# Softmax attention: masked by zeros set on GpSimd instead of mask products, and score products over all 128 rows of the array

## Chip, cores, metric

The kernel runs on one core of a Trainium2 chip. The metric is the device time of one execution in microseconds, the median of several runs. PE is the matmul engine, PEld its loading of the stationary operand, DVE the vector engine, ACT the scalar engine, POOL GpSimd, SP the engine that issues transfers.

## The reference

Two transformer layers on `x` of (4, 1024, 128): softmax attention, a mixture of experts, a second attention (with feature maps), and a low-rank FFN, each with a layer norm before it and a residual sum. The change lies in the first attention alone:

```python
qvk = (h @ Wqvk).reshape(b, s, 3, H, HD)            # b 4, s 1024, H 16, HD 8
q, v, k = (qvk[:, :, 0], qvk[:, :, 1], qvk[:, :, 2])
scores = jnp.einsum('bshi,bthi->bsth', q, k)
mask = jnp.where(jnp.arange(s)[None, :] > jnp.arange(s)[:, None], -jnp.inf, 0.0)
scores = (scores + mask[None, :, :, None]) / math.sqrt(d)
weights = jax.nn.softmax(scores, axis=2)
wv = jnp.einsum('bsth,bthi->bshi', weights, v).reshape(b, s, d)
return wv @ Wo
```

Query s sees the keys t up to s. The maximum of a query's masked scores is taken off before the exponential.

## The kernel before

**Operands.** Each of q and k (8 numbers a head) is split into three bf16 parts, and the nine pairings of parts lie under each other: `q_stack` and `k_stack` hold 72 rows of data (`KROWS`) per head and position. The 73rd row of `q_stack` is minus the row maximum of a query (`neg_max`, sent there by SP in `send_max`), and that of `k_stack` is ones, so that one product gives the score minus the maximum. SP loads the 72 rows by six transfers a group of heads (`load_stack`), and for the next batch again (`reload`).

**Rounds.** The stage goes through 4 batches of 4 groups (`NG`) of 4 heads (`HG`), in all 16 rounds. A round has twelve tiles (`GROUPS`): a half of 512 queries (`qh`) and a block of 128 keys (`kt`), four blocks for the first half and eight for the second. Eight of the twelve touch the diagonal: the four of the first half and the last four of the second. Their width is 512, 384, 256 and 128 queries. For each tile:

- PE: `scores` (L424) makes the score of each of the four heads in one of three PSUM buffers. On a diagonal tile a second product (L436) adds `mask_kq`, -1e38 above the diagonal, through an identity matrix.
- ACT: an exponential for each head (L517) into `probs`, two buffers by turns. It waits for the weighing of the tile two before (`pv_done`).
- PE: `weigh_group` (L439) multiplies `probs` of the tile before by the values in fp32, four heads side by side in four column strips, into `psO`. It comes after the four scores of the present tile and what stands between them. `v_aug` has a column of ones, which gives the sums of the softmax.
- DVE takes the sums out after each half (`take_sums`), PE turns them (`out`), DVE divides.

**Between the scores** PE carries out items, at most one after each score (`EARLY`), by the plan of `d_items` (L171): the 32 row maxima of the next round (`max_scores` L343: products over 72 rows, a mask product L352, a reduction on DVE L557) in the first nine tiles, with two PSUM buffers `psD`; and in the first three groups of a batch the work that follows the attention of the batch before (`AFTER`: output product, norm, router, top-k, picks) and prepares the next (`BEFORE`: norm, q, k, v). The last round of all has no maxima. Before the first round stand the preparation of batch 0 and its first 32 maxima.

**Setup.** POOL builds the constants (L301 to L324): identity matrices, two masks, and one memset of 9 partitions of `k_stack` from row 64 on (L320). PE begins when it is done (`setup_done` 2). After that POOL has nothing to do until the experts.

## Time and profile before

| | |
|---|---|
| median of 3 runs | 2250.2 us (2246.31 to 2284.75) |
| the profiled execution's own time | 2255.42 us |
| its span | 2253.7 us |
| granted TensorE clock, mean | 0.863 |
| busy PE, DVE, ACT, POOL | 1782.2, 1499.0, 834.9, 448.4 us |
| 512 mask products of the scores (L436) | 114.9 us busy, 234 ns each |
| 768 score products (L433) | 273.3 us busy, 372 ns each |
| 768 exponentials (L517) | 351.6 us busy, 492 ns each |

Busy times of an engine can overlap (PE's products are pipelined, and their ends are modelled). The granted clock is the share of full speed, 2.4 GHz, that PE was given; 0.5 is 1.2 GHz. Times within the execution are counted from its first instruction.

### The profile page before, as it was taken

The page shows a single profiled execution, that of the slowest core. Times are in us where ns is not written, and L with a number is a line of the kernel's source. Part 1 is how long each engine was busy: PE and PEld are TensorE (multiplying, and loading weights), DVE is VectorE, ACT ScalarE, POOL GpSimd, SP SyncE. Part 2 cuts the span into 40 slices and gives each one's busy share as a digit, 9 for nine tenths or more (in the row PEclk, how much of TensorE's full clock was granted, in tenths as well). Part 3 has the DMA queues.
Part 4 walks back from the last instruction along what each step waited for, and adds up shares of the span by engine and source line. Part 5 has one row for each costly group of instructions (what it writes and reads, how often), then busy time and mean ns, then how long its engine had stood idle before and what let it go on. Part 6 is the DMA issues. An engine that isn't in the chain of part 4 may idle for free. (4 is left out here: it accounts for less than half of the span.)

```text
span 2253.7 us, 29112 instructions
## 1 busy us (share of the span) xinstructions
PE 1782.2 (79%) x11589; PEld 1156.7 (51%) x11589; DVE 1499.0 (67%) x2323; ACT 834.9 (37%) x1410; POOL 448.4 (20%) x250
## 2 busy tenths in 40 slices
PE   2788988888788887466349988898888888889777
PEld 1233333343333433255237777777777777777522
DVE  4667667666766662522278888888888888887332
ACT  0154543354445445100134443444444334443212
POOL 4000000000000000156223333333333333332000
PEclk9589977698879779665579999999999999999877
DMA  2515200220211000245200000000000000000000
GB/s 86 117 39 143 56 15 24 57 43 15 67 34 22 15 1 1 73 99 103 75 5 10 10 10 10 10 6 10 10 10 10 10 10 10 6 1 1 4 19 19
DMA packets 91587, 71.44 MB, mean 32 GB/s; under 512 B 26401, under 2 KB 84130, under 8 KB 89154
## 3 DMA queue, kind: packets, MB, share of 16 engines
q1 hardware_dynamic: 85314, 64.40, 10.8%
q0 software_dynamic: 6144, 5.25, 1.5%
q8 instruction: 90, 1.47, 0.3%
q14 instruction: 39, 0.32, 0.0%
HBM read 45.17 MB, written 24.30 MB: 31 GB/s over the span
## 5 line engine op out<-in xcount | busy, mean ns | idle before, releaser
L517 ACT ACTIVATE probs<-psS 128x512 f32<-128x512 f32 (+3 forms) x768 | 351.6, 492 | 415.4 <-PE psS L436 255.6
L557 DVE TENSOR_REDUCE row_max<-psD 128x1 f32<-128x128 f32 (+7 forms) x512 | 370.6, 754 | 185.4 <-PE psD L352 179.7
L1044 POOL TENSOR_TENSOR feat<-feat,den 128x2048 f32<-128x2048 f32 x64 | 231.8, 3622 | 645.1 <-DVE den L1330 645.1
L351 PE MATMUL psD<-k_stack,q_stack 72*128 72x512 bf16 (+3 forms) x768 | 250.9, 385 | 75.6 <-DVE row_max L557 50.4
L433 PE MATMUL psS<-q_stack,k_stack 73*128 73x512 bf16 (+3 forms) x768 | 273.3, 372 | 9.2 <-ACT probs L517 6.6
L1174 PE MATMUL psD<-v,atT 128*128 128x128 f32 x1024 | 193.9, 281 | 49.6 <-DVEq L1322 46.7
L794 POOL DMA_INDIRECT xs<-x_rows,slot_row x32 | 34.2, 1068 | 922.2 <-PEq L835 912.8
L448 PE MATMUL psO<-probs,v_aug 128*32 128x512 f32 (+3 forms) x1536 | 195.7, 587 | 0.0
L1174 PEld LDWEIGHTS psD<-v,atT 128*128 128x128 f32 x1024 | 154.6, 194 | 70.2 <-DVEq L1322 52.5
L1225 ACT ACTIVATE feat<-feat 128x2048 f32<-128x2048 f32 x64 | 122.5, 1913 | 147.2 <-DVEq L1323 146.8
L1177 PE MATMUL psD<-state,qfT 128*128 128x128 f32 x896 | 173.2, 275 | 0.0
L351 PEld LDWEIGHTS psD<-k_stack,q_stack 72*128 72x128 bf16 x768 | 67.7, 108 | 191.5 <-DVE row_max L557 123.2
L433 PEld LDWEIGHTS psS<-q_stack,k_stack 73*128 73x128 bf16 x768 | 81.7, 107 | 153.3 <-ACT probs L517 71.7
L1230 ACT COPY v<-psS 128x512 f32<-128x512 f32 x64 | 37.6, 587 | 318.7 <-PE psS L1133 318.7
L1329 DVE TENSOR_REDUCE den<-feat 128x32 f32<-128x2048 f32 x64 | 146.0, 2282 | 8.4 <-DVE feat L1321 8.4
L1359 DVE TENSOR_TENSOR atT<-psD,upper 128x1024 f32<-128x1024 f32 x64 | 78.4, 1225 | 104.2 <-PE psD L1163 104.2
L1187 PE MATMUL psD<-v,feat 128*128 128x128 f32 x1024 | 127.7, 285 | 15.8 <-DVE yh L1372 15.8
L1126 PE MATMUL psD<-wf,xnT 128*128 128x512 f32 x256 | 127.0, 621 | 15.9 <-DVE state L1384 14.6
L1177 PEld LDWEIGHTS psD<-state,qfT 128*128 128x128 f32 x896 | 136.0, 192 | 0.0
L1187 PEld LDWEIGHTS psD<-v,feat 128*128 128x128 f32 x1024 | 121.9, 199 | 23.0 <-DVE yh L1372 23.0
L1155 PE MATMUL psS<-identF,feat 128*128 128x128 f32 x1024 | 126.1, 282 | 2.9 <-DVE feat L1336 2.9
L352 PE MATMUL psD<-mask_qk,identB 128*128 128x128 bf16 x512 | 127.9, 250 | 0.0
(194 smaller groups left out, 2928.5 us busy)
## 6 DMA issues: line engine op xcount, KB each, us to landing
q_stack<-q_parts SPq DMA_DIRECT2D x48, 192.0 KB
k_stack<-k_parts SPq DMA_DIRECT2D x48, 192.0 KB
y_sums<-xe SPq DMA_DIRECT2D x16, 512.0 KB, 5.6
rows<-y_sums SPq DMA_DIRECT2D x128, 64.0 KB, 1.9
q_parts<-parts SPq DMA_DIRECT2D x4, 768.0 KB, 3.7
k_parts<-parts SPq DMA_DIRECT2D x4, 768.0 KB, 3.5
x_rows<-xe SPq DMA_DIRECT2D x4, 768.0 KB, 3.8
wg<-in_L_ffn_w_gate SPq DMA_DIRECT2D x16, 192.0 KB, 2.7
```

The lines of the kernel that those rows point to most:

```text
L351: nc.tensor.matmul(ps[:, k0:k1], q, k_stack[0:KROWS, hd, k0:k1], start=True, stop=k1 < w)
L352: d_give(nc.tensor.matmul(ps[:, w - P:w], identB[:], mask_qk[:], start=False, stop=True))
L433: last = nc.tensor.matmul(ps[:, 0:w], k_stack[:, hd, kt * P:(kt + 1) * P], q_stack[:, hd, q0:q0 + w], start=True, stop=not diag)
L448: last = nc.tensor.matmul(psO[j * VW:(j + 1) * VW, q0 - qh * HALF:HALF], v_aug[:, kt, g * HG + j, :], probs[:, n % 2, j, 0:w], start=kt == ...
L517: nc.scalar.activation(probs[:, n % 2, j, 0:w], psS[:, (S_.pos - 1) % 3, 0:w], ACT.Exp, scale=SCALE).then_inc(exp_done, 1)
L557: d_done(nc.vector.reduce_max(row_max[:, i:i + 1], ps[:, 0:(qt + 1) * P], AX))
L1044: nc.gpsimd.tensor_tensor(f, f, den[:, t % 2, s].unsqueeze(2).broadcast_to([P, 2 * H1, FD]), ALU.mult).then_inc(scaled, 1)
L1126: last = nc.tensor.matmul(ps[:, n * 512:(n + 1) * 512], xnT[:, (t % 2) * P:(t % 2 + 1) * P], wf[:, s, n * HH:(n + 1) * HH, :].rearrange("p ...
L1174: last = nc.tensor.matmul(ps[:, c:c + P], atT[:, hh, :], wide(v1[:, k], hh), start=True, stop=t == 0)
L1177: last = nc.tensor.matmul(ps[:, c:c + P], qfT[:, hh, :], wide(state[:, k], hh), start=False, stop=True)
L1187: last = nc.tensor.matmul(ps[:, c:c + P], feat[:, k, 1, hh].rearrange("p g f -> p (g f)"), wide(v1[:, k], hh), start=True, stop=True)
L1329: dep(nc.vector.reduce_sum(den[:, k, s], feat[:, k, s].rearrange("p h g f -> p (h g) f"), AX))
```

## The change

- The mask products of the scores go, and `mask_kq`. Instead POOL, for each of the 8 diagonal tiles of the 16 rounds, waits for the tile's four exponentials and sets the first 128 columns of the four heads in `probs` to zero above the diagonal by one `affine_select` of 128 x 4 x 128. PE's weighing of a diagonal tile waits for that (`zeroed`) in place of the exponentials.
- `q_stack` and `k_stack` have 128 rows: 72 of data, 55 of zeros, and row 127 with minus the maximum and the ones. The scores multiply over 128 rows, the products of the row maxima over the first 127. POOL fills rows 64 to 127 of both with zeros in the setup, as fp32 words. The ones of row 127 come by a transfer from a tile of ones, ahead of the first `send_max`, and count in `max_in`.
- The code takes a lag `LAG` between a tile's scores and its weighing as a constant. It is 1, as before, and with it the places of the items and of `take_sums`, and the number of `probs` buffers, come out as they were.

```diff
@@ -59,6 +59,7 @@
     HALF = 512
     NH = S // HALF
     VW = 32
+    LAG = 1
 
     q_parts = nc.dram_tensor("q_parts", (2 * SPLITS - 1, P, S), BF16, kind="Internal").ap()
     k_parts = nc.dram_tensor("k_parts", (SPLITS, P, S), BF16, kind="Internal").ap()
@@ -111,16 +112,16 @@
             rw_sb = sb("rw_sb", [E, D])
             rwT = sb("rwT", [P, E])
             mask_qk = sb("mask_qk", [P, P], BF16)
-            mask_kq = sb("mask_kq", [P, P], BF16)
             rank = sb("rank", [P, HALF])
             spare = sb("spare", [P, 1])
             parts = sb("parts", [P, 2, SPLITS, S], BF16)
             rest = sb("rest", [P, 2, S])
-            q_stack = sb("q_stack", [KROWS + 1, H, S], BF16)
-            k_stack = sb("k_stack", [KROWS + 1, H, S], BF16)
+            q_stack = sb("q_stack", [P, H, S], BF16)
+            k_stack = sb("k_stack", [P, H, S], BF16)
+            ones = sb("ones", [P, P], BF16)
             v_aug = sb("v_aug", [P, NT, H, VW])
             v_next = sb("v_next", [P, NT, D])
-            probs = sb("probs", [P, 2, HG, HALF])
+            probs = sb("probs", [P, LAG + 1, HG, HALF])
             row_max = sb("row_max", [P, HG * NT])
             neg_max = sb("neg_max", [HG * NT, P], BF16)
             o_sb = sb("o_sb", [P, HALF])
@@ -171,9 +173,9 @@
             def d_items(b, first, last, g, n):
 
                 items = []
-                if n == 1 and (g > 0 or not first):
+                if n == LAG and (g > 0 or not first):
                     items.append(("out", b, g - 1, NH - 1) if g > 0 else ("out", b - 1, NG - 1, NH - 1))
-                if n == FILL - 4:
+                if n == FILL - 5 + LAG:
                     items.append(("out", b, g, 0))
                 if g + 1 < NG or not last:
                     b2, g2 = (b, g + 1) if g + 1 < NG else (b + 1, 0)
@@ -230,13 +232,15 @@
 
                     def send_max(b, g):
                         sp.wait_ge(negmax_ready, NG * b + g + 1)
-                        sp.dma_start(q_stack[KROWS:KROWS + 1, g * HG:(g + 1) * HG, :].rearrange("o h t -> o (h t)"),
+                        sp.dma_start(q_stack[P - 1:P, g * HG:(g + 1) * HG, :].rearrange("o h t -> o (h t)"),
                                      neg_max[:]).then_inc(max_in, 16)
 
                     def begin():
                         send_parts(0)
                         for g in range(NG):
                             load_stack(0, g)
+                        sp.wait_ge(setup_done, 2)
+                        sp.dma_start(k_stack[P - 1:P, :, :].rearrange("o h t -> o (h t)"), ones[:]).then_inc(max_in, 16)
                         sp.wait_ge(setup_done, 1)
                         send_max(0, 0)
                         sp.dma_start(x_rows[T:T + CAP], xe[0:CAP, 0, :]).then_inc(zero_out, 16)
@@ -305,27 +309,33 @@
                         done(nc.gpsimd.affine_select(out=m[:], in_=m[:], compare_op=ALU.not_equal, fill=1.0, base=0,
                                                      pattern=[[-1, P]], channel_multiplier=1))
                     done(nc.gpsimd.memset(mask_qk[:], 0.0))
-                    done(nc.gpsimd.memset(mask_kq[:], 0.0))
 
                     done(nc.gpsimd.affine_select(out=mask_qk[:], in_=mask_qk[:], compare_op=ALU.is_ge, fill=MASKED,
                                                  base=0, pattern=[[-1, P]], channel_multiplier=1))
-                    done(nc.gpsimd.affine_select(out=mask_kq[:], in_=mask_kq[:], compare_op=ALU.is_ge, fill=MASKED,
-                                                 base=0, pattern=[[1, P]], channel_multiplier=-1))
                     for m in range(P // E):
                         done(nc.gpsimd.iota(rank[m * E:(m + 1) * E, :], pattern=[[-1, HALF]], base=-m * HALF, channel_multiplier=0,
                                             allow_small_or_imprecise_dtypes=True))
                         done(nc.gpsimd.iota(spare[m * CAP:(m + 1) * CAP, :], pattern=[[0, 1]], base=0, channel_multiplier=1,
                                             allow_small_or_imprecise_dtypes=True))
                     done(nc.gpsimd.memset(first_keys[:], 0.0))
-                    done(nc.gpsimd.memset(k_stack[64:KROWS + 1, :, :], 1.0))
+                    for stack in (q_stack, k_stack):
+                        done(nc.gpsimd.memset(stack[64:P, :, :].rearrange("p h t -> p (h t)").bitcast(F32), 0.0))
+                    done(nc.gpsimd.memset(ones[:], 1.0))
                     done(nc.gpsimd.memset(v_aug[:], 0.0))
                     done(nc.gpsimd.memset(v_aug[:, :, :, HD:HD + 1], 1.0))
                     done(nc.gpsimd.memset(eps_col[:], LN_EPS))
                     pool.sem_inc(setup_done, 1)
+                    for m in range(B * NG * len(GROUPS)):
+                        qh, kt = GROUPS[m % len(GROUPS)]
+                        if kt * P >= qh * HALF:
+                            pool.wait_ge(exp_done, m * HG + HG + 3)
+                            square = probs[:, m % (LAG + 1), :, 0:P]
+                            nc.gpsimd.affine_select(out=square, in_=square, compare_op=ALU.is_ge, fill=0.0, base=0,
+                                                    pattern=[[0, HG], [1, P]], channel_multiplier=-1).then_inc(zeroed, 1)
 
                 @block.tensor
                 def _(pe):
-                    D_, S_ = Tally(), Tally()
+                    D_, S_, zeros = Tally(), Tally(), Tally()
 
                     def d_take():
 
@@ -344,11 +354,11 @@
                         if i == 0:
                             pe.wait_ge(stack_in[g], (b + 1) * (16 * STACK_DMAS))
                         ps = d_take()
-                        q = q_stack[0:KROWS, hd, qt * P:(qt + 1) * P]
+                        q = q_stack[0:P - 1, hd, qt * P:(qt + 1) * P]
                         w = (qt + 1) * P
                         for k0 in range(0, w, 512):
                             k1 = min(w, k0 + 512)
-                            nc.tensor.matmul(ps[:, k0:k1], q, k_stack[0:KROWS, hd, k0:k1], start=True, stop=k1 < w)
+                            nc.tensor.matmul(ps[:, k0:k1], q, k_stack[0:P - 1, hd, k0:k1], start=True, stop=k1 < w)
                         d_give(nc.tensor.matmul(ps[:, w - P:w], identB[:], mask_qk[:], start=False, stop=True))
 
                     def turn(rows):
@@ -429,12 +439,8 @@
                         w = (qh + 1) * HALF - q0
                         pe.wait_ge(exp_done, S_.step())
                         ps = psS[:, (S_.pos - 1) % 3, :]
-                        diag = kt * P >= qh * HALF
-                        last = nc.tensor.matmul(ps[:, 0:w], k_stack[:, hd, kt * P:(kt + 1) * P],
-                                                q_stack[:, hd, q0:q0 + w], start=True, stop=not diag)
-                        if diag:
-                            last = nc.tensor.matmul(ps[:, 0:P], identB[:], mask_kq[:], start=False, stop=True)
-                        last.then_inc(s_full, 1)
+                        nc.tensor.matmul(ps[:, 0:w], k_stack[:, hd, kt * P:(kt + 1) * P],
+                                         q_stack[:, hd, q0:q0 + w], start=True, stop=True).then_inc(s_full, 1)
 
                     def weigh_group(b, g, n):
 
@@ -443,10 +449,13 @@
                         w = (qh + 1) * HALF - q0
                         if kt == 0:
                             pe.wait_ge(o_free, b * (NG * NH) + NH * g + qh + 1)
-                        pe.wait_ge(exp_done, b * S_PER + (g * len(GROUPS) + n) * HG + HG + 3)
+                        if kt * P >= qh * HALF:
+                            pe.wait_ge(zeroed, zeros.step())
+                        else:
+                            pe.wait_ge(exp_done, b * S_PER + (g * len(GROUPS) + n) * HG + HG + 3)
                         for j in range(HG):
                             last = nc.tensor.matmul(psO[j * VW:(j + 1) * VW, q0 - qh * HALF:HALF],
-                                                    v_aug[:, kt, g * HG + j, :], probs[:, n % 2, j, 0:w],
+                                                    v_aug[:, kt, g * HG + j, :], probs[:, n % (LAG + 1), j, 0:w],
                                                     start=kt == 0, stop=q0 + P == (qh + 1) * HALF)
                         last.then_inc(pv_done, 1)
 
@@ -462,25 +471,26 @@
 
                     def batch(b, first, last):
                         for g in range(NG):
-                            pe.wait_ge(max_in, (NG * b + g + 1) * 16)
+                            pe.wait_ge(max_in, (NG * b + g + 2) * 16)
                             for n in range(len(GROUPS)):
                                 items = d_items(b, first, last, g, n)
                                 for j in range(EARLY):
                                     scores(g, n, j)
                                     for it in items[j:j + 1]:
                                         item(*it)
-                                if n > 0:
-                                    weigh_group(b, g, n - 1)
+                                if n >= LAG:
+                                    weigh_group(b, g, n - LAG)
                                 elif g > 0:
-                                    weigh_group(b, g - 1, len(GROUPS) - 1)
+                                    weigh_group(b, g - 1, len(GROUPS) - LAG + n)
                                 elif not first:
-                                    weigh_group(b - 1, NG - 1, len(GROUPS) - 1)
+                                    weigh_group(b - 1, NG - 1, len(GROUPS) - LAG + n)
                                 for j in range(EARLY, HG):
                                     scores(g, n, j)
                                 for it in items[EARLY:]:
                                     item(*it)
                         if last:
-                            weigh_group(b, NG - 1, len(GROUPS) - 1)
+                            for n in range(len(GROUPS) - LAG, len(GROUPS)):
+                                weigh_group(b, NG - 1, n)
                             item("out", b, NG - 1, NH - 1)
                             for kind in POST + LAST:
                                 item(kind, b, 0, 0)
@@ -514,7 +524,7 @@
                                 act.wait_ge(pv_done, b * (NG * len(GROUPS)) + len(GROUPS) * g + n + 1)
                                 for j in range(HG):
                                     act.wait_ge(s_full, S_.step())
-                                    nc.scalar.activation(probs[:, n % 2, j, 0:w], psS[:, (S_.pos - 1) % 3, 0:w], ACT.Exp,
+                                    nc.scalar.activation(probs[:, n % (LAG + 1), j, 0:w], psS[:, (S_.pos - 1) % 3, 0:w], ACT.Exp,
                                                          scale=SCALE).then_inc(exp_done, 1)
                                 for it in d_items(b, first, last, g, n):
                                     item(*it)
...
```

## Rows read from the trace of the kernel before

**Rows 1.** The page, part 2: PE's granted clock in tenths, 40 slices of the span.

```profile
PEclk9589977698879779665579999999999999999877
```

**Rows 2.** Chosen stretches: us, busy PE, PEld, DVE, ACT, POOL, granted clock, DMA share, GB/s.

```profile
94.24:885.86 791.62, 674.62 (x4407) 289.42 (x4407) 518.44 (x954) 372.15 (x791) 0.00 (x0) 0.84 0.16 41
...
115.00:129.00 14.00, 14.00 (x53) 4.94 (x52) 7.09 (x12) 5.83 (x10) 0.00 (x0) 0.50 0.00 0
...
1200.00:1430.00 230.00, 202.63 (x1472) 172.54 (x1471) 192.86 (x231) 96.34 (x124) 82.96 (x39) 0.99 0.03 9
```

**Rows 3.** Groups by line: of PE at 115 to 129 us, and of the page.

```profile
L433 PE MATMUL psS<-q_stack,k_stack 73*128 73x512 bf16 x11 | 6.9, 632 | 0.0
...
L1155 PE MATMUL psS<-identF,feat 128*128 128x128 f32 x1024 | 126.1, 282 | 2.9 <-DVE feat L1336 2.9
```

**Rows 4.** Chosen stretches, around one fall of the clock.

```profile
293.00:296.00 3.00, 0.39 (x4) 0.08 (x2) 2.85 (x16) 0.60 (x1) 0.00 (x0) 0.99 0.01 3
296.00:309.00 13.00, 11.41 (x46) 4.15 (x47) 8.32 (x20) 7.32 (x11) 0.00 (x0) 0.50 0.00 1
```

**Rows 5.** Chosen stretches: three of the sixteen rounds, the third with extra items.

```profile
451.92:489.46 37.54, 33.88 (x270) 14.40 (x266) 25.41 (x39) 21.88 (x48) 0.00 (x0) 1.00 0.16 33
759.28:802.46 43.18, 39.87 (x270) 16.96 (x266) 25.70 (x39) 22.25 (x48) 0.00 (x0) 0.83 0.01 1
142.24:195.76 53.52, 43.38 (x302) 19.37 (x298) 41.98 (x77) 24.96 (x51) 0.00 (x0) 0.94 0.19 53
```

**Rows 6.** Timeline at full clock: start us, us, engine, line, operation.

```profile
696.29 0.22 PE L433 MATMUL psS<-q_stack,k_stack 73*128 73x128 bf16 x1
...
696.35 0.22 PE L436 MATMUL psS<-mask_kq,identB 128*128 128x128 bf16 x1
...
696.41 0.22 PE L433 MATMUL psS<-q_stack,k_stack 73*128 73x128 bf16 x1
```

**Rows 7.** Chosen stretch: the 32 maxima before the first round.

```profile
63.20:94.20 31.00, 22.77 (x81) 7.13 (x81) 23.95 (x33) 0.00 (x0) 0.00 (x0) 0.50 0.51 106
```

**Rows 8.** Timeline of the setup: start us, us, engine, line, operation.

```profile
0.32 0.10 POOL L1556 MEMSET const-float32-0.0<- 128x1 f32 x1 [0.32 <-issue]
...
2.79 0.28 POOL L305 TENSOR_SCALAR_AFFINE_SELECT identF<-identF 128x128 f32<-128x128 f32 x1 [0.24 <-POOL identF L304]
...
7.10 13.74 POOL L320 MEMSET k_stack<- 9x16384 bf16 x1
...
25.07 0.36 PE L457 MATMUL psO<-identF,rw_sb 64*128 64x64 f32 x1 [25.07 <-POOLq L324]
```

**Rows 9.** A timeline, two single lines (ns min/median/max), a transfer (KB, us to landing).

```profile
1302.67 0.35 DVE L1330 RECIPROCAL den<-den 128x32 f32<-128x32 f32 x1
...
1303.10 3.62 POOL L1044 TENSOR_TENSOR feat<-feat,den 128x2048 f32<-128x2048 f32 x1 [11.33 <-DVE den L1330]
...
L1033 POOL TENSOR_TENSOR rows<-rows x32: 453/1391/1397, 1096.7 to 2002.2; 128x128 f32<-128x128 f32 x32
...
L702 DVE COPY w_dh<-Wqvk_sb x2: 9505/9566/9628, 11.3 to 11.5; 128x128 f32<-128x128 f32 x2
...
q_stack<-neg_max SPq DMA_DIRECT2D x16, 8.0 KB, 1.8
```

**Rows 10.** Timelines: a diagonal tile's last exponentials, and its weighing, three tiles.

```profile
693.28 0.87 ACT L517 ACTIVATE probs<-psS 128x384 f32<-128x384 f32 x2
...
695.38 0.85 PE L448 MATMUL psO<-probs,v_aug 128*32 128x384 f32 x8
...
696.88 0.60 ACT L517 ACTIVATE probs<-psS 128x128 f32<-128x128 f32 x2
...
699.39 0.42 PE L448 MATMUL psO<-probs,v_aug 128*32 128x128 f32 x8
...
665.25 0.49 ACT L517 ACTIVATE probs<-psS 128x384 f32<-128x384 f32 x1 [0.19 <-PE psS L436]
...
669.94 0.85 PE L448 MATMUL psO<-probs,v_aug 128*32 128x384 f32 x8
```

More of the change, by code:

```diff
@@ L151, in build @@
             xe_ready, xe_out, zero_out = sem("xe_ready"), sem("xe_out"), sem("zero_out")
+            zeroed = sem("zeroed")
             keys_ready, keys_moved = sem("keys_ready"), sem("keys_moved")
@@ L336, in d_give @@
                         ins.then_inc(d_full, 1)
-                    pe.sem_inc(pv_done, 2)
+                    pe.sem_inc(pv_done, LAG + 1)
                     pe_in = Tally()
@@ L722, in batch @@
                                     item(*it)
-                                if n == 0 and g > 0:
+                                if n == LAG - 1 and g > 0:
                                     take_sums(b, g - 1, len(GROUPS) - 1).then_inc(o_free, 1)
-                                elif n == 0 and not first:
+                                elif n == LAG - 1 and not first:
                                     take_sums(b - 1, NG - 1, len(GROUPS) - 1)
                                     take_values()
-                                if n == HALF // P:
-                                    take_sums(b, g, n - 1).then_inc(o_free, 1)
+                                if n == HALF // P + LAG - 1:
+                                    take_sums(b, g, n - LAG).then_inc(o_free, 1)
                                 for it in items[EARLY:]:
```

2 lines of the change are left out of this document (1 added, 1 removed).

## The prediction

> **What bounds the kernel now.** I begin with the page's row of PE's granted clock in 40 slices [rows 1]. The attention before the experts fills slices 2 to 16, where the clock wanders between 0.5 and 0.9; from slice 21 on it stands at 0.9 or more. The change touches the first stretch alone. Next, the busy time in chosen stretches. The sixteen rounds (four batches, four groups of heads) take 791.62 us, with PE busy 674.62, DVE 518.44, ACT 372.15 and POOL nothing, at a mean clock of 0.84 [rows 2]. With two levels, 1.2 and 2.4 GHz, that is 2 x 0.16 x 791.62 = 253 us at the lower one. PE is the bound, and its clock decides by how much.
>
> The reader should then compare three stretches [rows 2]. From 115 to 129 us PE is busy for all 14.00 us, and the clock is 0.50. In the second attention, from 1200 to 1430 us, PE is busy 88% of the time at 0.99. So it is not busy time that the first lacks. What runs there most are score products over 73 rows of the array [rows 3], with their like over 72 for the row maxima; the later stage works over all 128. The clock falls where PE stands: it is busy 0.39 of 3 us at 293 to 296, waiting for DVE, and the next 13 us run at 0.50 with PE busy 11.41 [rows 4]. So a short stand costs a long slow stretch, as long as narrow products follow it.
>
> **What a slow microsecond costs.** Rounds without extra items for the batches beside them do equal work. One takes 37.54 us at clock 1.00 (a second is equal to it), another 43.18 at 0.83 [rows 5]: 5.64 us more for 2 x 0.17 x 43.18 = 14.7 us at the lower level, 0.38 us for each. Three quarters of the loss hide behind DVE and ACT.
>
> **The change, part by part.**
>
> Score products over 128 rows. 768 score products go from 73 to 128 rows and the 768 pieces for the row maxima from 72 to 127. Their columns stay, and a product's duration here goes with columns: a 73-row piece of 128 columns and a 128-row mask product both take 0.22 us [rows 6]. The direct cost is nothing. What may change is the clock, since the array then works in all its rows, as in the stage that stands at 0.99. Rounds without items should then stay at the full level, as two do already. Those with items (nine of them: DVE then also does norms, top-k and picks) still make PE stand. The best of them today is at 0.94 over 53.52 us [rows 5], 6.4 us at the lower level; I let each keep 8, together 72. Saved: (253 - 72) x 0.38 = 69 us. Ends: nothing if padding does not count, 96 if all comes back. I take a value near the upper end, because the dense 128-row stage is the nearest row for what PE will then be doing. Whether zeros count as data no row settles; in the later stage 1024 transposes multiply by an identity matrix, 127 zeros in 128 [rows 3], and the clock stays up there.
>
> The Trainium skill, page "TensorE: Matmul & The Clock Gate", Part 1, says that the gate is set by how busy the PE has been recently. By that rule the stretch at 115 us would be at 2.4 GHz; the trace disagrees (busy 14.00 of 14.00 at 0.50). By that rule the padding gives 0 instead of 69 us, and the sum would lose its largest term; that is the first rival.
>
> Mask products. 512 of them go. One occupies PE for 0.06 us at the full level (from its start at 696.35 to the next score product at 696.41 [rows 6]), so for 0.12 at half the clock. Together that is 31 or 61 us of PE. Not all lies on the path: in rounds with items PE also waits for DVE, and in the three tiles at a round's end PE and ACT take turns. There a tile gains twice 0.06, as its score is ready earlier and the weighing follows earlier. I take two thirds of 31: 20 us. Ends 7 (the last round and the round ends alone) and 31.
>
> First products. Before the first round, 63.2 to 94.2 us, 32 maxima run at 0.50 with DVE busy 23.95 of 31 us [rows 7]. DVE bounds them, so at most 7 us go, at least 0. I take 3.
>
> The select. Each of 128 diagonal tiles gets one select of 128 x 512 on POOL, idle in this stage. The nearest rows are a select of 128 x 128 at 0.28 us and a memset of one element at 0.10 [rows 8]: 1.45 ns an element, so 0.84 us. It stands between the last exponential and the weighing. A hop from another engine to POOL is 0.08 us (1303.02 to 1303.10 [rows 9]); I take the same on to PE. The path is 1.00 us. Cover: PE puts the next tile's four scores first. The tightest cases are the two tiles before a round's last: exponential done at 694.15, weighing at 695.38, 1.23 us; without two masks 1.11. The round's last tile has 697.48 to 699.39, 1.91 us; the loosest of the eight has 665.74 to 669.94, 4.20 [rows 10]; the other four lie between these two. So the select is just covered. If it cost four times 0.28 = 1.12, the excess of 0.2 us would meet some 40 tiles (two in 15 rounds, all in the last round, which has no maxima): 8 us. At the price ratio that POOL shows for one shape (1391 over 453 ns [rows 9]) it would be 2.6 us, a path of 2.8: 1.7 us at each of the 40 tiles is 68, with the looser ones about 90. I take 4. Behind the wait stand PE's weighing and all later products; ACT waits for the weighing before it overwrites the probabilities, DVE before it takes the sums. After the last tile nothing covers it: 1 us.
>
> POOL and DVE can hold each other up: two copies of 128 x 128 within SBUF took 9.5 us, from 11.3 on, while POOL filled k_stack from 7.10 to 20.84 [rows 8, 9]. In nine rounds 8 selects of 0.84 us, 60 us in all, lie beside DVE work of which some 40% is not row maxima out of PSUM (42 us busy against 25.4 [rows 5]). Ends 0 and 24; I take 5, since few coincide.
>
> Setup. One memset of 13.74 us [rows 8] becomes two of half as many (8,192) wider elements, the same sum; a mask's two instructions go, one fill comes. Zero. The transfer of ones waits for the setup, over at 25.07 us [rows 8], and stands on SP behind the stack loads and ahead of the first row of maxima, for which products run to 94 us [rows 7]. They hide it; without that cover it costs one landing, 1.8 us for the like [rows 9], once. The later moves in the code keep their places at a lag of 1.
>
> **Sum.** -69 - 20 - 3 + 4 + 1 + 5 = -82 us. The profiled execution took 2255.4 us, so 2173; the median is 5 lower, 2250.2, so **2168**.
>
> **Rivals.**
> 1. Padding does not move the clock. For it: a zero is no work. Against it: full busy time at 0.50. Then two thirds of 31 to 61 us remain, less 10 for the select, the tail and DVE: 2219 to 2240. The clock might even sink a little, as the mask products were 128 rows wide. The rule quoted above from the Trainium skill would have it this way.
> 2. All comes back: 96 of clock, 31 of masks, 7 of first products, POOL free: 2116. For it: a few rounds stand at 1.00 already. Against it: the stands for DVE stay.
> 3. The select becomes the path, slower than before. Place: between the last exponential and the weighing of 128 tiles. From the 1.11 us of cover each further microsecond costs 40 us at first, and up to 128 once all eight tiles of a round are uncovered. A path of 2.8 us eats the 92 us of gains, 3.2 us makes the kernel over 2% slower, and four selects at the dear 1.39 us each (5.6 us) would give about 2600. Against it: the 0.28 us row; POOL does nothing else, and DVE mostly reads PSUM.
>
> **Chances.** Forecast 0.70 (own range 2140 to 2200), all back 0.12, no clock 0.13, select 0.05 (0.04 slower, 0.01 even). About 2% is what a measurement of this kernel can tell from no change, that is 2205 and 2295. Faster 0.82, same 0.14, slower 0.04. The range 2115 to 2212 holds nearly all of the forecast and rival 2.
>
> **What would show it.** The clock over the sixteen rounds at 0.93 or more, with rounds without items below 37 us; score products and maxima at unchanged durations for the same clock; no mask line for the score; POOL with 128 selects of about 0.84 us; weighings that wait for POOL by little, at the round ends alone. A clock near 0.84 again would sink the largest term; selects above 1.1 us, with PE waiting for POOL in most rounds, the fourth.

## The result and the profile after

The changed kernel takes 2183.9 us (median of 4 runs, 2181.9 to 2186.7) against 2250.2: a ratio of 0.968 [0.9642, 0.9718] (0.9705 by the two medians alone). It is faster by 66 us, and the forecast was 82. The profiled execution took 2186.7 us, its span 2185.0, both 68.7 less than before; this difference is taken apart below.

The page, part 2, two rows of 40 slices (busy or granted share in tenths):

```profile
POOL 4001100110010110474223333333333233332000
PEclk9799998999999995755699999999999999999877
```

Beside [rows 1], slices 3 to 15 now stand at 0.9, but for one at 0.8, where they wandered down to 0.6; the dip behind them (slices 16 to 20, before 17 to 21), which the change does not touch, is there in both. POOL works a little where it did nothing.

Chosen stretches of after (us; busy PE, PEld, DVE, ACT, POOL; granted clock; DMA share; GB/s): the first 32 maxima, the sixteen rounds from the first exponential to the last, the second round (with items), a round without items.

```profile
63.00:92.40 29.40, 19.96 (x81) 6.46 (x79) 23.31 (x33) 0.00 (x0) 0.00 (x0) 0.67 0.54 113
...
94.39:816.78 722.39, 575.78 (x3881) 236.27 (x3878) 515.88 (x953) 364.93 (x789) 84.42 (x127) 0.94 0.17 44
...
129.94:182.39 52.45, 41.33 (x270) 18.08 (x266) 41.44 (x76) 24.68 (x51) 6.20 (x9) 0.93 0.19 53
...
417.05:453.74 36.69, 32.08 (x237) 12.58 (x234) 25.43 (x39) 21.62 (x48) 5.09 (x9) 1.00 0.16 34
```

The same kind of stretch before, from the first exponential to the last:

```profile
96.33:885.38 789.05, 672.05 (x4391) 288.06 (x4389) 517.87 (x953) 370.40 (x789) 0.00 (x0) 0.84 0.16 40
```

Read the clock first: 0.84 became 0.94, that is 2 x 0.16 x 789 = 252 us at the lower of the two levels (1.2 GHz) against 2 x 0.06 x 722 = 87. PE is busy for a smaller share (80%, before 85%) at the higher clock. DVE's and ACT's work is what it was. Then the difference of the span: 1.9 us come before the first exponential (96.33 to 94.39), 66.7 in the rounds (789.05 to 722.39), and 0.1 behind them (1368.3 and 1368.2). Nothing was given back later, and nothing gained outside this stage.

The groups of the lines that changed (busy us, mean ns of one; idle us of the engine before them, what ended it):

```profile
L361 PE MATMUL psD<-k_stack,q_stack 127*128 127x512 bf16 (+3 forms) x768 | 226.2, 352 | 95.3 <-DVE row_max L567 66.3
L333 POOL TENSOR_SCALAR_AFFINE_SELECT probs<-probs 128x512 f32<-128x512 f32 x128 | 85.1, 665 | 707.7 <-ACT probs L527 707.7
L442 PE MATMUL psS<-q_stack,k_stack 128*128 128x512 bf16 (+3 forms) x768 | 244.3, 344 | 13.5 <-ACT probs L527 10.8
```

The 768 score products take 244.3 us where they took 273.3. Wider rows cost nothing: in a round without items at full clock 24 products of 512 columns have a mean of 380 ns, before the change 382. By line, before (660 to 697 us) and after (612.65 to 649.34 us):

```profile
L433 PE MATMUL psS<-q_stack,k_stack 73*128 73x512 bf16 x24 | 9.1, 382 | 0.0
...
L442 PE MATMUL psS<-q_stack,k_stack 128*128 128x512 bf16 x24 | 9.0, 380 | 0.0
```

The select is 665 ns, not 840. Who waits for it, over the whole span (us in total, times, longest):

```profile
PEld psO L457 <- POOL probs L333: 1.8, 3, 1.0
PE psO L457 <- POOL probs L333: 0.9, 2, 0.5
```

Two matmul waits and three of weight loads in 128 selects. Of the three loads two stand at 181.82 and 365.28 us, each near a round's end and behind a select that took unusually long (1.54 and 1.32 us), and the third behind the last tile of all, where it waits 0.98 us. The tightest kind of tile, at a round's end (start us, us, engine, line, operation):

```profile
449.32 1.26 ACT L527 ACTIVATE probs<-psS 128x384 f32<-128x384 f32 x3 [0.17 <-PE psS L442]
...
450.64 0.64 POOL L333 TENSOR_SCALAR_AFFINE_SELECT probs<-probs 128x512 f32<-128x512 f32 x1 [2.71 <-ACT probs L527]
...
451.57 0.85 PE L457 MATMUL psO<-probs,v_aug 128*32 128x384 f32 x8
```

From the last exponential (450.58) to the weighing (451.57) are 0.99 us. The hop to POOL takes 0.06, the select 0.64 and ends at 451.28: 0.29 us are left over, and the hop on to PE (0.06 us in e6 below) comes out of them. Narrow, but it holds.

The setup is as long as before. Its timeline, with two copies on DVE, and PE's first product behind it:

```profile
6.41 6.92 POOL L322 MEMSET q_stack<- 64x8192 f32 x1
...
11.28 2.20 DVE L712 COPY w_dh<-Wqvk_sb 128x128 f32<-128x128 f32 x2 [11.28 <-DMA rw_sb<-in_L_ffn_router_w]
13.39 6.95 POOL L322 MEMSET k_stack<- 64x8192 f32 x1
...
24.81 0.36 PE L466 MATMUL psO<-identF,rw_sb 64*128 64x64 f32 x1 [24.81 <-POOLq L327]
```

6.92 + 6.95 us against 13.74 [rows 8], and PE begins at 24.81 against 25.07. The transfer of the ones was not the 1.8 us of [rows 9], as it goes through while the stacks are loaded (KB, median us to landing):

```profile
k_stack<-ones SPq DMA_DIRECT2D x1, 32.0 KB, 21.6
```

Issued at 63.24 it landed at about 84.8, ahead of the end of the first maxima at 92.4, so it stayed hidden. By these figures some 8 us more would have put it on the path.

### The profile page after: what moved, and what is told of

It reads as the page before. It is cut to its first block and busy times, and to the rows that moved or that the text cites. A ratio compares the mean times of both kernels' runs of the same rounds, so it can differ in the third digit from the quotient of the medians.

```text
span 2185.0 us, 28216 instructions
## 1 busy us (share of the span) xinstructions
PE 1682.9 (77%) x11077; PEld 1104.2 (51%) x11077; DVE 1489.1 (68%) x2323; ACT 829.4 (38%) x1410; POOL 533.3 (24%) x378
## 5 line engine op out<-in xcount | busy, mean ns | idle before, releaser
L527 ACT ACTIVATE probs<-psS 128x512 f32<-128x512 f32 (+3 forms) x768 | 346.2, 492 | 356.1 <-PE psS L442 351.4
L361 PE MATMUL psD<-k_stack,q_stack 127*128 127x512 bf16 (+3 forms) x768 | 226.2, 352 | 95.3 <-DVE row_max L567 66.3
L333 POOL TENSOR_SCALAR_AFFINE_SELECT probs<-probs 128x512 f32<-128x512 f32 x128 | 85.1, 665 | 707.7 <-ACT probs L527 707.7
L442 PE MATMUL psS<-q_stack,k_stack 128*128 128x512 bf16 (+3 forms) x768 | 244.3, 344 | 13.5 <-ACT probs L527 10.8
L457 PE MATMUL psO<-probs,v_aug 128*32 128x512 f32 (+3 forms) x1536 | 170.7, 517 | 1.0 <-POOL probs L333 0.9
L361 PEld LDWEIGHTS psD<-k_stack,q_stack 127*128 127x128 bf16 x768 | 63.4, 100 | 199.2 <-DVE row_max L567 148.8
L442 PEld LDWEIGHTS psS<-q_stack,k_stack 128*128 128x128 bf16 x768 | 74.5, 101 | 142.3 <-ACT probs L527 82.0
L1346 DVE TENSOR_SCALAR feat<-feat 128x2048 f32<-128x2048 f32 x64 | 120.9, 1890 | 0.0
```

The source lines that it names most:

```text
L361: nc.tensor.matmul(ps[:, k0:k1], q, k_stack[0:P - 1, hd, k0:k1], start=True, stop=k1 < w)
L442: nc.tensor.matmul(ps[:, 0:w], k_stack[:, hd, kt * P:(kt + 1) * P], q_stack[:, hd, q0:q0 + w], start=True, stop=True).then_inc(s_full, 1)
L457: last = nc.tensor.matmul(psO[j * VW:(j + 1) * VW, q0 - qh * HALF:HALF], v_aug[:, kt, g * HG + j, :], probs[:, n % (LAG + 1), j, 0:w], sta ...
L527: nc.scalar.activation(probs[:, n % (LAG + 1), j, 0:w], psS[:, (S_.pos - 1) % 3, 0:w], ACT.Exp, scale=SCALE).then_inc(exp_done, 1)
```

## The experiments

My theory: the padded rows raise the clock and that is the bulk of the gain; the masks are the small remainder; the select is free as long as its path fits in the cover of about one microsecond. The rivals: the gain comes from taking 512 products off PE (and the padding does nothing), or the select and its wait eat a part that could be won back.

| kernel | chip | median us | ratio to before [95%] | rounds us | clock in them |
|---|---|---|---|---|---|
| before | | 2250.2 | | 789.05 | 0.84 |
| after | | 2183.9 | 0.968 [0.9642, 0.9718] | 722.39 | 0.94 |
| e1: padding alone | A | 2194.55 | 0.9697 [0.964, 0.9754] | 727.84 | 0.95 |
| e2: select alone, 73 rows | A | 2260.75 | 0.9991 [0.9961, 1.002] | 786.42 | 0.81 |
| e3: no select | A | 2188.63 | 0.9676 [0.9618, 0.9734] | 721.36 | 0.94 |
| e4: 96 rows | A | 2206.87 | 0.9756 [0.9697, 0.9814] | 737.45 | 0.91 |
| e9: the changed kernel again | B | 2182.95 | 0.9702 [0.9646, 0.9759] | 718.77 | 0.95 |
| e10: idle products | B | 2179.27 | 0.9682 [0.9627, 0.9738] | 713.40 | 0.99 |
| e8: maxima without masks | B | 2183.04 | 0.97 [0.9643, 0.9757] | 715.19 | 0.94 |
| e7: lag 2 | B | 2173.77 | 0.9657 [0.9601, 0.9712] | 709.58 | 0.97 |
| e5: ones in k's padding | C | 2183.56 | 0.9687 [0.9624, 0.9749] | 717.94 | 0.95 |
| e6: two selects | C | 2198.11 | 0.9744 [0.9682, 0.9805] | 732.12 | 0.94 |
| e11: lag 2, idle products | C | 2174.0 | 0.9637 [0.9576, 0.9698] | 708.88 | 0.99 |
| e12: padding alone, lag 2 | C | 2182.52 | 0.9673 [0.9612, 0.9734] | 714.54 | 0.98 |

Rounds are counted from the first exponential to the last, in one profiled execution each. The same kernel gave 722.39 and 718.77 (after and e9), so a difference of 4 us between two such numbers means nothing by itself. Of the kernel before only one execution was profiled, on yet another chip than e1 and e2, and its times scatter more (2249.57 to 2274.84 us on chip A), so differences to its 789.05 are less sure still. Kernels of one chip share their runs of the kernel before; chip A was slower than the others (before 2261.64 there, 2251.52 on B, 2257.34 on C), so medians are compared within a chip, and ratios between them.

### Which half of the change: e1 and e2

e1 keeps the padded stacks and takes the masks back, without a select (lines shortened):

```diff
-                        nc.tensor.matmul(... q_stack[:, hd, q0:q0 + w], start=True, stop=True).then_inc(s_full, 1)
+                        last = nc.tensor.matmul(... q_stack[:, hd, q0:q0 + w], start=True, stop=not diag)
+                        if diag:
+                            last = nc.tensor.matmul(ps[:, 0:P], identB[:], mask_kq[:], start=False, stop=True)
```

> The padding alone: stacks of 128 rows, the 512 mask products of the scores kept, no select on POOL. Theory A (the padding lifts PE's clock, and that is nearly all of the gain): 2188 to 2203 us, with about 90 us at the lower clock level in the sixteen rounds, as in the changed kernel. Rival B (the padding does nothing, the gain is the mask products'): 2245 to 2255 us, some 250 us at the lower level.

e2 keeps the select and multiplies over 73 rows (72 for the maxima). In short, not line by line:

```diff
-  q_stack[P - 1:P, ...]   k_stack[P - 1:P, ...]     # where the maximum and the ones are sent
+  q_stack[73 - 1:73, ...] k_stack[73 - 1:73, ...]
-  k_stack[:, hd, ...], q_stack[:, hd, ...]          # scores; maxima [0:P - 1]
+  k_stack[0:73, hd, ...], q_stack[0:73, hd, ...]    # scores; maxima [0:73 - 1]
```

> The select alone: mask products gone, select on POOL, but score products over 73 rows and maxima over 72 as before. Theory A: 2232 to 2252 us; the clock stays as low as before or lower (250 us or more at the lower level), since the mask products were 128 rows wide. Rival B: about 2184 us.

Chosen stretches of e1, columns as above: the sixteen rounds, a round without items.

```profile
95.63:823.47 727.84, 586.41 (x4338) 261.91 (x4389) 514.74 (x953) 367.10 (x789) 0.00 (x0) 0.95 0.17 44
...
709.83:747.31 37.48, 33.20 (x264) 14.31 (x265) 25.42 (x39) 21.84 (x49) 0.00 (x0) 1.00 0.03 7
```

And of e2: two rounds without items, one with items, the sixteen.

```profile
662.80:699.52 36.72, 32.15 (x235) 12.61 (x233) 25.42 (x39) 21.63 (x48) 5.07 (x9) 1.00 0.15 33
760.87:803.52 42.65, 39.17 (x235) 14.63 (x233) 25.95 (x39) 21.81 (x49) 5.08 (x9) 0.80 0.03 9
481.40:545.85 64.45, 54.16 (x287) 23.14 (x285) 41.91 (x101) 24.97 (x52) 5.61 (x9) 0.70 0.13 31
96.06:882.48 786.42, 660.66 (x3881) 261.40 (x3878) 521.21 (x953) 366.41 (x789) 84.77 (x127) 0.81 0.16 40
```

e1 has all the work of before and its rounds are 61.2 us shorter (the medians on chip A differ by 67.1); e2 has the work of after and gains 2.6 in the rounds, and nothing that can be told in the median, which lies above the 2232 to 2252 that I had expected (on a chip where before took 2261.64). The rival that the products taken off PE are the gain has fallen. What goes with e2's small gain is its clock: 0.81, less than before, and over the whole execution 0.839 to 0.850 in its ten runs against 0.851 to 0.864 in the thirteen of before on that chip. Without the 512 mask products 2 x 0.19 x 786 = 299 us of the rounds lie at the lower level, not 252, and part of what their going saves is paid back there. They went over 128 rows among narrow scores; whether it is their height or only their number that held the clock up, no run separates. Among padded products the loss of as many moved the clock by 0.01 or less (0.95 in e1, 0.94 and 0.95 in after and e9, and 0.94 in e8 below).

The Trainium skill, page "TensorE: Matmul & The Clock Gate", Part 1, has the gate follow how busy the PE has been recently. The rows here disagree: e2's rounds have PE busy 84% of the time at 0.81, after's 80% at 0.94, with the same instructions over 73 and over 128 rows.

### Is the select on the path: e3 and e6

e3 drops POOL's loop, and every weighing waits for the exponentials, so that nothing masks the scores:

```diff
-                        if kt * P >= qh * HALF:
-                            pe.wait_ge(zeroed, zeros.step())
-                        else:
-                            pe.wait_ge(exp_done, ...)
+                        pe.wait_ge(exp_done, ...)
```

> The changed kernel without the select and without PE's wait for it (the scores are left without any mask). Theory A (the select is covered): 2184 us, within 4. Rival C (the select, its wait or its sharing of SBUF with DVE takes the missing 14 us back): 2165 to 2175 us.

The sixteen rounds of e3:

```profile
93.68:815.04 721.36, 566.09 (x3828) 236.11 (x3878) 514.86 (x953) 364.45 (x789) 0.00 (x0) 0.94 0.17 44
```

722.39 and 718.77 with the select, 721.36 without. Its median, 2188.63, stands on chip A, where the changed kernel was not run; the ratios to before are 0.9676 and 0.968. So the select costs nothing that can be told, and there is nothing to win back.

e6 does each select twice, to see how thin the cover is:

```diff
+                            done(nc.gpsimd.affine_select(out=square, in_=square, ...))
                             nc.gpsimd.affine_select(out=square, in_=square, ...).then_inc(zeroed, 1)
```

> The changed kernel with each select done twice, one after the other: the path from the last exponential to the weighing grows by some 0.8 us. If the cover is what the traces show (about 1.0 us at the two tightest tiles of a round and in the last round, 1.65 or more elsewhere), some 40 tiles come out of cover by up to 0.6 us: 10 to 25 us slower than the changed kernel. If the select lies off the path altogether: the same time.

Who waits for POOL in e6:

```profile
PE psO L459 <- POOL probs L335: 7.3, 16, 0.8
PEld psO L459 <- POOL probs L335: 12.7, 25, 1.3
```

One of those waits, the tile that is shown above of after:

```profile
452.78 0.63 POOL L335 TENSOR_SCALAR_AFFINE_SELECT probs<-probs 128x512 f32<-128x512 f32 x1
...
453.47 0.85 PE L459 MATMUL psO<-probs,v_aug 128*32 128x384 f32 x8 [0.39 <-POOL probs L335]
```

0.7 us more on the path put the weighing on POOL's heels (452.78 + 0.63 + 0.06 = 453.47), and the rounds became 10 to 14 us longer than those of after, e9 and e5. e6 is 14.5 us above e5, which stood on the same chip and differs from after only in what the padding holds. The mechanism of the third rival is real, and its price is of the right size: 0.7 us less the 0.23 left over (0.29 less the hop to PE), at 40 us for each, are 19 us for 40 tiles, where 25 weight loads were seen to wait. The select's true length is what keeps it out.

### What the clock follows: e4, e5 and e10

e4 is e2 with 96 in place of 73.

> The changed kernel with stacks of 96 rows in place of 128 (maxima over 95). If the clock follows the rows by degrees: 2195 to 2225 us with 120 to 200 us at the lower level. If 96 rows do no better than 73: about the time of the select alone. If three quarters of the rows are as good as all: 2184 us.

```diff
-                            nc.tensor.matmul(ps[:, k0:k1], q, k_stack[0:P - 1, hd, k0:k1], ...)
+                            nc.tensor.matmul(ps[:, k0:k1], q, k_stack[0:96 - 1, hd, k0:k1], ...)
```

The sixteen rounds of e4:

```profile
96.17:833.62 737.45, 594.95 (x3881) 242.61 (x3878) 517.11 (x953) 365.24 (x789) 84.27 (x127) 0.91 0.17 43
```

By degrees, then: 73, 96 and 128 rows give 786.4, 737.5 and 722.4 us at 0.81, 0.91 and 0.94. About three quarters of the way lie below 96 rows.

e5 fills k's padding with ones in place of zeros (the number is two bf16 ones in an fp32 word), so that only q's is zero:

```diff
-                    for stack in (q_stack, k_stack):
+                    for stack, fill in ((q_stack, 0.0), (k_stack, 1.0019378662109375)):
-                        done(nc.gpsimd.memset(stack[64:P, :, :].rearrange("p h t -> p (h t)").bitcast(F32), 0.0))
+                        done(nc.gpsimd.memset(stack[64:P, :, :].rearrange("p h t -> p (h t)").bitcast(F32), fill))
```

> The changed kernel with numbers of about 1 in rows 72 to 126 of the k stack instead of zeros (those of the q stack stay zero, so the scores are the same). If the clock goes by the rows that an instruction names and not by what stands in them: the time of the changed kernel, ratio 0.968 to 0.971. If zeros count for less than data: faster than it by 5 us or more, with less than 75 us at the lower level.

2183.56 us, and rounds as with zeros:

```profile
94.79:812.73 717.94, 561.06 (x3828) 236.17 (x3878) 515.67 (x953) 364.74 (x789) 84.23 (x127) 0.95 0.17 44
```

It is the rows that an instruction covers that matter here, not what k's rows hold. Padding with data in both operands was not tried, as it would change the scores.

e10 gives PE something to do where it stands for DVE: fp32 products of 128 x 512, whose results nobody reads, into the score buffer that is free, ahead of each item in which DVE works (two before statistics and norms, four before top, one before each pick):

```diff
+                    FILLERS = {"stats": 2, "stats+": 2, "norm": 2, "norm+": 2, "top": 4, "pick": 1}
+                    def filler(count):
+                        pe.wait_ge(exp_done, S_.now() + 1)
+                        for _ in range(count):
+                            nc.tensor.matmul(psS[:, S_.pos % 3, :], identF[:], rank[:], start=True, stop=True)
...
+                        if kind in FILLERS and S_.pos > 0:
+                            filler(FILLERS[kind])
```

> The changed kernel with idle work for PE, whose result nobody reads, where DVE has an item of its own (fp32 products of 128 x 512 into the free score buffer: two beside stats and norm, four beside top, one beside each pick). Theory A (what is left at the lower clock level follows the stands of PE for DVE): the 87 us at the lower level in the rounds fall below 40, and at 0.3 us for each the time falls by 10 to 20 us against the changed kernel. Rival D (the rest has another cause, or PE has no room): the lower level stays near 87 us and the time is the same or up to 30 us longer.

e9 is the changed kernel once more, on the same chip:

> The changed kernel itself once more, as the one to compare with on this chip: 2184 us where the kernel before takes 2250, ratio 0.968.

The sixteen rounds of e10, and then of e9:

```profile
93.37:806.77 713.40, 601.56 (x4001) 247.15 (x3998) 515.37 (x953) 363.66 (x789) 85.14 (x127) 0.99 0.17 44
```

```profile
94.09:812.86 718.77, 570.47 (x3881) 236.66 (x3878) 516.01 (x953) 364.82 (x789) 85.13 (x127) 0.95 0.17 44
```

The clock is back nearly everywhere (0.99), by 31 us more of busy PE. The reward is small: 2 x 0.05 x 719 = 72 us at the lower level became 14, and the rounds are 5.4 us shorter, the median 3.7 (2178.29 to 2180.21 against 2182.34 to 2186.84), where I had expected 10 to 20. Net of the time that the products themselves take, these 58 us gave back no more than 0.1 us each. That they lie where DVE sets the pace is the likely reason (the largest sum of PE's waits for one line of DVE, its reductions of the maxima, is 66.5 us in e9), but no run shows what the same clock would give without the added products. "All comes back", the second rival, put the time at 2116; here the clock is at 0.99 and the time 63 us above that.

### More masks away: e8

e8 leaves out the 512 mask products of the row maxima as well (L362), so that a maximum is taken over up to 127 more keys than the query sees:

```diff
-                        nc.tensor.matmul(ps[:, k0:k1], q, ..., start=True, stop=k1 < w)
-                        d_give(nc.tensor.matmul(ps[:, w - P:w], identB[:], mask_qk[:], start=False, stop=True))
+                        last = nc.tensor.matmul(ps[:, k0:k1], q, ..., start=True, stop=True)
+                        d_give(last)
```

> The changed kernel without the 512 mask products of the maxima: the maximum then goes over whole blocks of 128 keys, the masked ones among them, which softmax allows as long as the exponentials do not vanish. If a mask product costs its 0.06 us of PE wherever PE is the bound: 10 to 25 us faster than the changed kernel. If, as with the scores' masks, most of it lies beside waits or comes back as a lower clock: 0 to 10 us.

Its rounds and what lies behind them:

```profile
94.18:809.37 715.19, 551.05 (x3402) 193.41 (x3401) 513.12 (x952) 360.53 (x789) 84.13 (x127) 0.94 0.17 44
809.37:2182.20 1372.83, 1080.13 (x7084) 858.18 (x7076) 928.65 (x1294) 461.60 (x619) 426.06 (x229) 0.88 0.09 22
```

The median is that of e9 (2183.04 and 2182.95). 512 products less are 3.6 us in the rounds, within the spread, and 4.6 us came on behind them (1372.83 against 1368.24 in e9). That last is no sign of e8: e6 and e12, which touch nothing behind the rounds, take 1371.84 and 1372.92 us there; why, no run settles. That PE's work on the maxima is not the path fits with what PE waits for there: 66.3 us for DVE's reductions at L361 in after.

### A version that beats both: e7, e11 and e12

The changed code has `LAG` as a constant. e7 sets it to 2, so that a weighing comes two tiles behind its scores, with three buffers of probabilities:

```diff
-    LAG = 1
+    LAG = 2
```

> The changed kernel with the lag between scores and weighing at 2 (three buffers of probabilities). Theory A (the select is covered at a lag of 1): the same within 6 us. Rival C (the wait for POOL shapes the rounds): 10 us faster or more.

e11 is e7 with the idle products of e10, and e12 is e1 (masks, no select) with a lag of 2:

> A lag of 2 and the idle work together, as a version that may beat all others. If both gains are of different kinds: 2168 to 2172 us where the kernel before takes 2251. If the lag has already taken what the idle work gave: 2172 to 2178.

> The padding with the mask products kept and no select, at a lag of 2. If the lag's gain of 9 us comes from where the sums are taken and turned, and not from the wait for POOL: some 5 to 10 us less in the rounds than the padding alone at a lag of 1 (727.8 us from the first to the last exponential). If it came from the wait for POOL: no gain, 728 us.

e7 takes 2173.77 us (2172.79 to 2175.53), 9.2 less than e9 on its chip, more than the 6 within which I had expected it, all of it in the rounds:

```profile
94.61:804.19 709.58, 559.20 (x3873) 230.85 (x3874) 513.05 (x953) 363.03 (x789) 82.16 (x127) 0.97 0.17 45
```

It is not the wait for POOL that goes, as PE hardly waited for POOL; and e12, which has no select, gains too: 714.54 us at 0.98, where e1 took 727.84 at 0.95 (13.3 us, and 5 to 10 were expected).

```profile
94.84:809.38 714.54, 571.28 (x4321) 256.34 (x4385) 511.12 (x953) 366.37 (x789) 0.00 (x0) 0.98 0.17 44
```

One place where it comes from can be seen. In after, DVE's copy of the sums of a half stands behind the statistics of the next batch, and PE stands for it:

```profile
146.19 1.63 DVE L595 BATCH_NORM_STATS2 stat<-x_all 128x6 f32<-128x128 f32 x8
...
148.53 0.66 DVE L702 COPY o_sb<-psO 128x512 f32<-128x512 f32 x1
...
149.33 1.08 PE L393 MATMUL psD<-identF,o_sb 128*128 128x128 f32 x4 [3.15 <-DVE o_sb L702]
```

With a lag of 2 the sums are taken at another tile. The waits of PE for that copy, in e7:

```profile
PE psD L393 <- DVE o_sb L702: 31.6, 29, 1.4
```

In after they are 37.0 us in as many waits (37.3 in e9), the longest 3.2; behind that stand four small products took 1.08 us, and 0.63 in e7. So 5.4 to 5.7 us of waiting go, and the clock's low share falls too (2 x 0.03 x 710 = 43 us against 72 in e9). How the 9.2 us divide between the two no run tells. The idle products add nothing to it that can be told: e11 took 2174.0 on another chip, and its rounds 708.88. Select for masks is worth about as much here as at a lag of 1: e12 stands 8.5 us above e11 on the same chip, 5.7 of them in the rounds, where e1 stands 5.4 above after and 9.1 above e9.

## Why the prediction was right or wrong

The forecast of faster held, 2183.9 lies in both ranges, and the mechanism was the one named; several terms of the sum were off. Three gains (clock, masks, first products) were put too high and two costs (select, POOL beside DVE) too dear, so the errors partly cancelled: that masks and select together came within 5 us of their sum is luck, as the one was 10 us or more too high and the other some 9 too dear. In the rounds the sum had -79 us (-69, -20, +4, +1, +5) and -66.7 were measured. The split below is sure to some 6 us, since for the padding alone the profiled rounds say 61.2 and the medians on chip A 67.1.

- **The clock, -69: mostly right, price somewhat high.** The very stand of [rows 4], 2.62 us of PE waiting for a row maximum, is there after the change too, but the 13 us behind it ran at 0.76 and not at 0.50:

```profile
276.00:279.00 3.00, 0.38 (x4) 0.24 (x3) 2.85 (x15) 0.60 (x1) 0.00 (x0) 0.92 0.01 3
279.00:292.00 13.00, 9.96 (x52) 3.89 (x51) 9.31 (x21) 7.70 (x12) 0.00 (x0) 0.76 0.00 1
```

  Over the rounds the clock stands at the lower level 31 times before and 21 times after, for 8.2 and 4.1 us on average: the stands stay, and what they cost is shorter, as the prediction had it. The padding alone (e1) gave -61.2. The microseconds regained were about as forecast, 252 - 73 = 179 against 253 - 72 = 181. But one is worth 61.2 / 179 = 0.34 us, not 0.38. (My remark that three quarters of the loss hide has the share the wrong way round: a microsecond at 1.2 GHz does the work of half a one at 2.4 and so costs 0.5 us at most. Of that 0.38 is three quarters, and a quarter hides. The sum does not use the remark.) I had priced all rounds by two rounds without items [rows 5]. In e2 such a pair says nearly the same, 42.65 - 36.72 = 5.93 us for 2 x 0.20 x 42.65 = 17.1, or 0.35; but the round with items at 64.45 us and 0.70 takes 57.02 in after at 0.91 (the next row), 7.43 us for 38.7 - 10.3 = 28.4, or 0.26. Over all nine rounds with items e2 to after gives 50.1 us for 178 low ones, or 0.28. There DVE is in the way sooner. Most of the low microseconds lay in rounds with items, and I had taken the price from the others.

```profile
454.23:511.25 57.02, 42.97 (x287) 20.15 (x285) 41.33 (x101) 25.04 (x53) 5.62 (x9) 0.91 0.14 35
```

- **The masks, -20: the step that failed.** With the padding in place (e1 to after) trading masks for selects gave -5.4 us, and to e9 and e5, which have after's work, -9.1 and -9.9 (in medians, e1 to e3 on chip A, which drops the masks without a select, -5.9); without it (before to e2) -2.6; at a lag of 2 (e12 to e7, on two chips) -5.0. In a round without items the gain is plain, 37.48 to 36.69 us, 0.025 for each of 32 masks against the 0.04 that two thirds of 0.06 had meant. And I had counted PE's time alone: the masks also kept PE at work, over all rows, and in e2 47 us more fell to the lower level when they went. At the 0.30 us between e2 and after ((786.42 - 722.39) / (299 - 87)) that is 14 us given back, so that the direct saving there would be about 17; this last is worked out, not measured. The remark sat in my first rival ("the clock might even sink a little") and not in the sum.
- **The select, +4, the tail, +1, and POOL beside DVE, +5: too dear.** Together about 1 us (e3), and that is within the spread; the tail's one was there (the 0.98 us of the last tile). The select takes 637 ns at the median, less than the 840 from the price of one-element and 128 x 128 instructions. Of 128 selects seven took over 0.7 us, all of them where DVE worked from SBUF to SBUF (subtraction and cast at L625 and L626, the copy at L706). One of them, and DVE's work beside it:

```profile
363.90 1.32 POOL L333 TENSOR_SCALAR_AFFINE_SELECT probs<-probs 128x512 f32<-128x512 f32 x1 [1.86 <-ACT probs L527]
```

```profile
363.50 1.23 DVE L625 TENSOR_TENSOR rest<-rest,parts 128x1024 f32<-128x1024 f32 x1
364.76 1.01 DVE L626 CAST parts<-rest 128x1024 bf16<-128x1024 f32 x1
```

  The cast's median is 0.69 us. So the two engines do hold each other up, seldom: 128 x (665 - 637) ns = 3.6 us of POOL in all. The Trainium skill, page "GPSIMD Engine Reference", Section 1, says that POOL's SBUF interface is shared with VectorE and that a DVE instruction with two SBUF inputs contends with it; the trace agrees (1.32 us beside such a subtraction, 0.64 at the median).

  The row that the +5 was read from tells something else than a rate. The two copies of [rows 9] end at 20.99 us, 0.15 behind the memset of 13.74 us that was running when they came:

```profile
11.30 9.69 DVE L702 COPY w_dh<-Wqvk_sb 128x128 f32<-128x128 f32 x2 [11.30 <-DMA rw_sb<-in_L_ffn_router_w]
```

  After the change they end at 13.48, 0.15 behind the end of the first, shorter memset (13.33), and take some 2 us each, not 9.5. In e1 the two ends are 14.16 and 14.01. The copies look to have waited that one instruction out; if so, the price goes with the length of POOL's instruction, and a select is short.
- **First products, -3:** -1.9, with the clock at 0.67 against 0.50 and DVE busy 23.31 of 29.40 us, as bound by DVE as was said. **Setup, 0:** it holds, though the ones took 21.6 us to land and not 1.8; the cover was real.
- **The rivals.** The first, that padding does not move the clock, falls with e1, e2 and e4. The second overrated what comes back: with the clock at 0.99 (e10) the time is 2179, as the last slow microseconds gave almost nothing net of the idle products. The third has its place and its price right (e6), and the true select stays below the cover by 0.2 to 0.3 us.
- **The signs to look for** were there but for one: 0.94 in the rounds, 36.69 us without items, unchanged products, waits for POOL of 0.9 us at round ends; the selects of 0.84 us came as 0.64. One reading of [rows 1] was wrong: slice 21 of before stands at 0.7 and the last three at 0.8, 0.7 and 0.7, so the clock is not at 0.9 or more from there on. Nothing in the sum rests on it.

In sum, by the profiled executions of before, e1 and after: -61.2 against -69 for the clock, -5.4 against -10 for masks and select together, -1.9 against -3. These make up the 13 us between -82 and -68.7.

## What to carry to other kernels

Where the clock is low although PE is busy, look at how many rows of the array the instructions name: here padding a contraction of 73 rows with zeros cost no time on PE (380 ns against 382) and was worth more than taking products away. Price a slow microsecond in each kind of stretch apart, as rounds with much work on DVE gave back 0.26 us of one, and the last of them 0.1 net of idle products, where the others gave 0.35; and before a full-height product is taken out, ask what clock the ones that stay will have. A select on an idle POOL is free as long as its path fits between the last exponential and the product that reads it: measure that cover in the tightest tile, not in the mean one.

## What was not expected of the hardware

- The granted clock went with the rows by degrees: 0.81, 0.91, 0.94 in the rounds at 73, 96, 128 rows, and the same with zeros (0.94, 0.95) as with ones (0.95) in k's padding.
- Without 512 small products of full height the clock of the narrow ones went from 0.84 to 0.81, and their going gave 2.6 us of the rounds (before and e2).
- A stand of PE of 2.62 us was followed by 13 us at 0.50 with products over 73 rows, and, at the same place after the change, by 13 us at 0.76 with products over 128.
- Two copies on DVE ended 0.15 us behind the POOL memset that was running when they came, at 20.99 us before and at 13.48 after.
- Idle products raised the clock from 0.95 to 0.99 for 3.7 us; a transfer of 32 KB took 21.6 us to land while others were loading; a select of 0.64 us took up to 1.54 beside DVE work within SBUF.
